# Loading x in one go, centring by a matrix product, and sending output tiles out during the last two steps

### Which function is being tuned?

```python
x = L0_attn_x
x = x + 0.5 * _L0_ffn_ref(_layernorm(x), ...)    # two layers of window attention and a gated MLP
x = x + _L0_attn_ref(_layernorm(x), ...)         # causal attention, 16 heads of 8
x = x + 0.5 * _L0_ffn_ref(_layernorm(x), ...)

def _layernorm(x, axis=-1, eps=1e-05):
    m = jnp.mean(x, axis=axis, keepdims=True)
    v = jnp.var(x, axis=axis, keepdims=True)
    return (x - m) / jnp.sqrt(v + eps)
```

### What does the change do?

All eight tiles of x are issued at once into eight places (pr and prT, which the steps use only later), and are turned through four banks; ScalarE copies the even tiles to xT and VectorE the odd ones. A matrix `cent`, the identity less 1/128, gives x minus its mean in one matrix product; Square and the last product read that from PSUM, and the subtraction on VectorE and its copy go. One ScalarE table set is loaded ahead of the first norm. The first and third norm take the even blocks first. Three large buffers are cleared by GpSimd instead of VectorE. In the last two steps of the last feed-forward block each slot turns one finished output tile and VectorE copies it to a place in qkn or t2, from where it is stored; the loops after the last step go.

```diff
+        cent = sb("cent", [P, P])
...
+        def ready_tile(cur, s):
+
+            layer0, lay, n = cur
+            return n * B + s if (layer0, lay) == (DEPTH, 2 * DEPTH) else None
+
+        def out_rows(i):
+
+            return (qkn, t2)[i // 4][:, i % 4 // 2, i % 2 * 512:(i % 2 + 1) * 512]
...
+        def x_rows(i):
+
+            return (pr, prT)[i // 4][:, i % 4 // 2, i % 2 * B:(i % 2 + 1) * B, :]
+
+        def centred_bank(p):
+
+            return (ps_qk, ps_s)[p % 4 // 2][:, p % 2, :]
+
+        EVEN_FIRST = list(range(0, BLOCKS, 2)) + list(range(1, BLOCKS, 2))
...
-            sp.dma_start(identf[:], identf_d).then_inc(const_in, 16)
+            sp.dma_start(identf[:], identf_d).then_inc(ident_in, 16)
+            for i in range(NT):
+                sp.dma_start(x_rows(i), x[:, i * P:(i + 1) * P, :].rearrange("b p d -> p b d")).then_inc(x_in[i], 16)
...
-
-            with sp.Fori(0, NT // 2) as i:
-                for u in range(2):
-                    sp.wait_ge(xt_ps, 2 * i + u + 1)
-                    sp.dma_start(prT[:, u, 0:B, :], x[:, bass.ds((2 * i + u) * P, P), :].rearrange("b p d -> p b d")).then_inc(x_in[u], 16)
...
-            with sp.Fori(0, NT // 2) as i:
-                for u in range(2):
-                    sp.wait_ge(o_sb, 2 * i + u + 3)
-                    sp.dma_start(out[:, bass.ds((2 * i + u) * P, P), :].rearrange("b p d -> p b d"), pr[:, u, 0:B, :]).then_inc(o_out[u], 16)
-            for u in range(2):
-                sp.wait_ge(o_out[u], 16 * (NT // 2 + 1))
+            for i in range(NT):
+                sp.wait_ge(o_sb, i + 1)
+                sp.dma_start(out[:, i * P:(i + 1) * P, :].rearrange("b p d -> p b d"), out_rows(i).rearrange("p (b d) -> p b d", b=B)).then_inc(o_out, 16)
+            sp.wait_ge(o_out, 16 * NT)
...
-            with pe.Fori(0, NT // 2) as i:
-                for u in range(2):
-                    pe.wait_ge(x_in[u], 16 * i + 16)
-                    pe.wait_ge(xt_sb, 2 * i + u + 1)
-                    for b in range(B):
-                        last = pe.transpose(ps_qk[:, u, b * P:(b + 1) * P], prT[:, u, b, :], identf[:])
-                    last.then_inc(xt_ps, 1)
-
-            def norm(k, src):
-
-                def mean(c):
-                    if c >= 4:
-                        pe.wait_ge(n_cen, k * BLOCKS + c - 3)
-                    pe.matmul((ps_qk, ps_s)[c % 4 // 2][:, c % 2, :], ones[:], src[:, c * CW:(c + 1) * CW],
-                              start=True, stop=True).then_inc(n_mean, 1)
-
-                def variance(c):
-                    pe.wait_ge(n_sq, k * BLOCKS + c + 1)
-                    if c >= 4:
-                        pe.wait_ge(n_log, k * BLOCKS + c - 3)
-                    pe.matmul(psr[:, c % 4, :], ones[:], chunks(t1)[:, c % 4, :], start=True, stop=True).then_inc(n_var, 1)
-
-                for c in range(4):
-                    mean(c)
-                for c in range(BLOCKS):
-                    variance(c)
-                    if c + 4 < BLOCKS:
-                        mean(c + 4)
+
+            def turn_x(i):
+
+                pe.wait_ge(x_in[i], 16)
+                if i >= 4:
+                    pe.wait_ge((xt_even, xt_odd)[i % 2], i // 2 - 1)
+                for b in range(B):
+                    last = pe.transpose(psr[:, i % 4, b * P:(b + 1) * P], x_rows(i)[:, b, :], identf[:])
+                last.then_inc(xt_ps, 1)
+
+            def centred(k, p, src, order):
+
+                if p >= 4:
+                    pe.wait_ge(n_out, 1 + k * BLOCKS + p - 3)
+                pe.matmul(centred_bank(p), cent[:], src[:, order[p] * CW:(order[p] + 1) * CW], start=True, stop=True).then_inc(n_mean, 1)
+
+            def spread(k, p):
+
+                pe.wait_ge(n_sq, k * BLOCKS + p + 1)
+                if p >= 4:
+                    pe.wait_ge(n_log, k * BLOCKS + p - 3)
+                pe.matmul(psr[:, p % 4, :], ones[:], chunks(t1)[:, p % 4, :], start=True, stop=True).then_inc(n_var, 1)
+
+            def norm(k, src, order, begun):
+
+                for p in range(begun, 4):
+                    centred(k, p, src, order)
+                for p in range(BLOCKS):
+                    spread(k, p)
+                    if p >= 2 and p + 2 < BLOCKS:
+                        centred(k, p + 2, src, order)
...
+                def turn_result(s):
+
+                    i = ready_tile(cur, s)
+                    if i is None:
+                        return
+                    need(pe, yo_done, 2 * DEPTH - 1, i, 2)
+                    if i < 2:
+                        need(pe, qkn_done, 2 * DEPTH - 1, NT - 1, B)
+                    else:
+                        pe.wait_ge(o_sb, i - 1)
+                    for b in range(B):
+                        last = pe.transpose(ps_qk[:, i % 2, b * P:(b + 1) * P], xT[:, b, i * P:(i + 1) * P], identf[:])
+                    last.then_inc(o_ps, 1)
...
-            pe.wait_ge(xt_sb, NT + 2)
-            norm(0, xf)
+                    turn_result(s)
+
+            pe.wait_ge(ident_in, 16)
+            for i in range(6):
+                turn_x(i)
+            pe.wait_ge(cent_done, 1)
+            pe.wait_ge(xt_even, 2)
+            pe.wait_ge(xt_odd, 2)
+            for p in range(4):
+                centred(0, p, xf, EVEN_FIRST)
+            for i in range(6, NT):
+                turn_x(i)
+            pe.wait_ge(xt_even, NT // 2)
+            pe.wait_ge(xt_odd, NT // 2)
+            norm(0, xf, EVEN_FIRST, 4)
...
-
-            with pe.Fori(0, NT // 2) as i:
-                for u in range(2):
-                    pe.wait_ge(o_stage, 2 * i + u + 1)
-                    pe.wait_ge(o_sb, 2 * i + u + 1)
-                    for b in range(B):
-                        last = pe.transpose(ps_qk[:, u, b * P:(b + 1) * P], prT[:, u, b, :], identf[:])
-                    last.then_inc(o_ps, 1)
...
-            for buf in (kT[:], vown[:], vprev[:]):
-                dve.memset(buf, 0.0).then_inc(memsets, 1)
...
-            def norm(k, src, dst, skewed):
-
-                def centred(c):
-                    dve.wait_ge(n_mean, k * BLOCKS + c + 1)
-                    if c >= 4:
-                        dve.wait_ge(n_out, 1 + k * BLOCKS + c - 3)
-                    dve.tensor_tensor(chunks(qkn)[:, c % 4, :], src[:, c * CW:(c + 1) * CW],
-                                      (ps_qk, ps_s)[c % 4 // 2][:, c % 2, :], ALU.subtract).then_inc(n_cen, 1)
-
-                def scaled(c):
-                    dve.wait_ge(n_rstd, k * BLOCKS + c + 1)
-                    dve.wait_ge(n_cen, k * BLOCKS + c + 1)
+            dve.wait_ge(ident_in, 16)
+            dve.tensor_tensor(cent[:], identf[:], ones[:], ALU.subtract).then_inc(cent_done, 1)
+            for i in range(1, NT, 2):
+                dve.wait_ge(xt_ps, i + 1)
+                dve.tensor_copy(xT[:, :, i * P:(i + 1) * P], psr[:, i % 4, :].rearrange("p (b t) -> p b t", b=B)).then_inc(xt_odd, 1)
+
+            def norm(k, dst, order, skewed):
+
+                for p in range(BLOCKS):
+                    c = order[p]
+                    dve.wait_ge(n_rstd, k * BLOCKS + p + 1)
                     for rows, at in ((slice(0, 64), 0), (slice(64, P), 1)) if skewed else ((slice(0, P), 1),):
                         at += c % 2 * CW
-                        last = dve.tensor_tensor(dst[rows, c // 2, at:at + CW], chunks(qkn)[rows, c % 4, :],
-                                                 chunks(t2)[rows, c % 4, :], ALU.mult)
+                        last = dve.tensor_tensor(dst[rows, c // 2, at:at + CW], centred_bank(p)[rows], chunks(t2)[rows, p % 4, :], ALU.mult)
                     last.then_inc(n_out, 1)
-
-                for c in range(4):
-                    centred(c)
-                for c in range(BLOCKS):
-                    scaled(c)
-                    if 1 <= c and c + 3 < BLOCKS:
-                        centred(c + 3)
 
...
+                def keep_result(s):
+
+                    i = ready_tile(cur, s)
+                    if i is None:
+                        return
+                    dve.wait_ge(o_ps, i + 1)
+                    dve.tensor_copy(out_rows(i), ps_qk[:, i % 2, :]).then_inc(o_sb, 1)
...
-
-            xf = xT[:, :, :].rearrange("p b t -> p (b t)")
-            dve.wait_ge(xt_sb, NT + 2)
-            norm(0, xf, y_in, True)
+                    keep_result(s)
+
+            norm(0, y_in, EVEN_FIRST, True)
             stage(0, 0)
             steps(dve, step, 0)
-            norm(1, xf, y_in, False)
+            norm(1, y_in, range(BLOCKS), False)
...
-            with dve.Fori(0, NT // 2) as i:
-                for u in range(2):
-                    dve.wait_ge(o_ps, 2 * i + u + 1)
-                    dve.tensor_scalar(prT[:, u, 0:B, :], xT[:, :, bass.ds((2 * i + u) * P, P)], 1.0, None, ALU.mult).then_inc(o_stage, 1)
...
-            with act.Fori(0, NT // 2) as i:
-                for u in range(2):
-                    act.wait_ge(xt_ps, 2 * i + u + 3)
```

(165 more changed lines are left out.)

### Where does the old version spend its time?

One profiled execution on the slowest core, in us unless ns is written; L12 is line 12 of the kernel. 1 busy time (PEld: TensorE's weight loads), 2 busy tenths in 40 slices (PEclk: granted clock), 3 DMA queues, 4 the chain that ended last, 5 costly groups with the idle time before them and its releaser, 6 DMA issues. The chain is left out here.

```text
span 2328.7 us, 46500 instructions
## 1 busy us (share of the span) xinstructions
PE 2080.2 (89%) x16800; PEld 1077.4 (46%) x16800; DVE 1658.9 (71%) x1935; ACT 1490.1 (64%) x3194; POOL 996.5 (43%) x861
## 2 busy tenths in 40 slices
PE   4589999999999876999999999868999999999996
PEld 2255555555555423334344343324555555555553
DVE  2478788887888637766666766347878888888883
ACT  4677677677777532366665666646776777677673
POOL 0376676666667404000000000008666676676660
PEclk8699999999999977699999999979999999999997
DMA  3011111111111004011110110011111111111111
GB/s 100 7 29 27 23 23 23 40 40 25 23 23 24 20 25 150 22 43 30 35 42 23 42 43 22 1 32 24 25 26 23 23 41 32 33 23 23 23 26 41
DMA packets 55790, 75.50 MB, mean 32 GB/s; under 512 B 8814, under 2 KB 28098, under 8 KB 55654
## 3 DMA queue, kind: packets, MB, share of 16 engines
q1 hardware_dynamic: 55653, 73.68, 12.3%
HBM read 30.79 MB, written 8.39 MB: 17 GB/s over the span
## 5 line engine op out<-in xcount | busy, mean ns | idle before, releaser
L1235 DVE TENSOR_REDUCE nm<-psr 128x1 f32<-128x640 f32 (+6 forms) x352 | 353.1, 1027 | 142.4 <-PE psr L862 141.1
L1576 POOL TENSOR_TENSOR t<-qkn,rope_n 128x512 f32<-128x512 f32 x256 | 396.3, 1569 | 99.8 <-DVE qkn L1048 99.8
L1563 POOL TENSOR_TENSOR pr<-pr,psum_e 128x512 f32<-128x512 f32 x256 | 261.6, 1043 | 369.6 <-DVE psum_e L1026 369.3
L1419 ACT ACTIVATE pr<-ps,nmax 128x128 f32<-128x128 f32 x1024 | 278.2, 387 | 10.5 <-DVE nmax L1076 10.1
L674 PE MATMUL ps<-wqkv_s,hs 128*128 128x512 f32 x512 | 249.1, 610 | 25.9 <-DVE hs L1007 11.8
L1407 ACT ACTIVATE prT<-psr 128x512 f32<-128x512 f32 x256 | 140.0, 596 | 195.2 <-PE psr L719 194.2
L1493 ACT ACTIVATE y_in<-ps 128x512 f32<-128x512 f32 x308 | 177.5, 597 | 130.9 <-PE ps L885 110.3
L1582 POOL TENSOR_TENSOR t<-t 128x512 f32<-128x512 f32 x128 | 221.3, 1729 | 85.4 <-DVE t L1058 76.7
L1599 POOL COPY gel<-y_att 128x256 f32<-128x256 f32 x16 | 6.4, 402 | 529.3 <-PE ps L898 529.2
L1493 ACT ACTIVATE t<-ps 128x512 f32<-128x512 f32 (+2 forms) x290 | 144.8, 529 | 114.1 <-PE ps L885 79.4
L1076 DVE TENSOR_REDUCE nmax<-ps 128x8 f32<-128x1024 f32 x128 | 155.8, 1218 | 72.2 <-PE ps L705 72.1
(11 more groups left out here) (180 smaller groups left out, 4265.9 us busy)
## 6 DMA issues: line engine op xcount, KB each, us to landing
vprev<-vown SPq DMA_DIRECT2D x260, 128.0 KB, 2.3
prT<-scratch_q SPq DMA_DIRECT2D x24, 144.0 KB
pr<-scratch_k SPq DMA_DIRECT2D x24, 144.0 KB
wqkv_s<-wqkv SPq DMA_DIRECT2D x4, 768.0 KB, 4.5
qkn<-scratch_q SPq DMA_DIRECT2D x20, 144.0 KB
vown<-scratch_k SPq DMA_DIRECT2D x20, 144.0 KB
oT<-scratch_q SPq DMA_DIRECT2D x20, 144.0 KB
qT<-scratch_k SPq DMA_DIRECT2D x20, 144.0 KB
```

Of the source, the lines that this page charges most:

```text
L1235: dve.tensor_reduce(nm[:, g % 2, heads[0]:heads[0] + len(heads), t], where[:, :, 0:(t + 1) * P] if 2 <= t < 4 else flat, axis=AX, op=ALU.m ...
L1419: last = act.activation(pr[:, u, j, :], ps_s[:, j // 4, (j % 4) * P:(j % 4 + 1) * P], ACT.Exp, bias=nmax[:, u, j:j + 1])
L1563: pool.tensor_tensor(half, half, psum_e[:, b % 2, 1, 4 * h:4 * h + 4].unsqueeze(2).broadcast_to([P, 4, P]), ALU.mult).then_inc(p_norm.sem, 1)
L1576: pool.tensor_tensor(dst, src, tab, ALU.mult).then_inc(t2_done.sem, 1)
```

### What were the times without the change?

| what | before |
|---|---|
| median of 3 runs | 2324.08 us (2323.6 to 2324.79) |
| the profiled execution, its time and its span | 2330.45 us, 2328.7 us |
| mean granted TensorE clock of the profiled execution | 0.954 |
| TensorE busy, matmuls | 2080.2 us (89%) |
| VectorE busy | 1658.9 us (71%) |
| ScalarE busy | 1490.1 us (64%) |
| GpSimd busy | 996.5 us (43%) |
| first weighing of values (L735) in two successive slots of the last step but one | at 2263.40 and 2272.67 us |

### What happened to the run time?

New time over old: 0.9689, so faster.

| what | before | after |
|---|---|---|
| median of 4 runs each | 2324.43 us (2323.6 to 2325.74) | 2252.68 us (2250.0 to 2254.68) |
| ratio after to before | | 0.9689 (95% interval 0.9677 to 0.970) |
| span of the profiled execution | 2328.7 us | 2248.1 us |
| mean granted TensorE clock of it | 0.954 | 0.970 |
| TensorE, VectorE, ScalarE busy | 89%, 71%, 64% | 92%, 73%, 65% |

What follows compares the result with a forecast made beforehand. Where the change acts, the prediction saw a serial chain, not one full engine: three norms, the load before, the result's turn after. Savings 40 (start) + 2 (first step) + 14 (norms two, three) + 8 (end) = 64; 2324 - 64 = 2260 us, range 2246 to 2274.

Steps and rivals of the forecast that it cites:

- 22.5 forecast for the table loads: First norm and first step: sixteen table loads (20.5 us) removed, and two more, some 2 us.
- 8 for the end: After the last write of xT: 15.4 us fall to about 5, turns cost some 2 back, 8 saved.
- two more in the first step: First step after the first norm: it loses two table loads, some 2 us.
- The first staged tile near 40 us: Start through the first norm: first tile staged near 40 us instead of 80.27, 40 us saved.
- tiles in place at 13: Start: with all of x loaded at once, its tiles are in place by about 13 us.
- eight blocks of 2.05: First norm: each block costs ScalarE's three functions, about 2.05 us, VectorE's 1.39 beside them; eight take 16.5 us.
- ends of 4: First norm: 4 us allowed for its ends, besides the eight blocks.
- 14 us were forecast, 7 each: Norms two and three: four middle blocks fall from 4.1 to about 2.1 us, ends shorten a little; 14 us together.
- middle blocks of 4.1 us: Norms two and three before the change: a middle block taken as 6.7 - 2.6 = 4.1 us, without table loads.
- The forecast's worry: Short norms: if TensorE stays at its slow clock, they keep their time; no chance given.
- The way to slower: Last two steps: VectorE's waits for turns hold all eight slots by 9.3 us, 74 us lost, 2334 us; slower 0.02.

### Why was the prediction right, and where its sizes were off?

**The main cause.** The kernel takes 71.75 us less because the serial stretches outside the long pipeline were shortened, most of all the way from the start to the first staged tile, which fell from 80.27 to 34.70 us. The largest single part is that ScalarE no longer reloads its tables in the first norm: with one table set loaded ahead, and nothing else changed, the kernel took 2299.49 us, 25.1 less. With the centring by a matrix product as well it took 2277.95 us, 21.5 less again. The new loading alone saved 14.4 us, in part because the first turn no longer waits for the clears of the large buffers (4.42 us, not 11.07); the new end alone saved 9.0 us. The four add up to 70.0 of the 71.75 us, so the parts hardly help or hinder each other; the rest is less than the 3 to 4 us by which each of these runs is uncertain.

**The sum.** 2260 us were forecast, between 2246 and 2274, and 2252.68 measured: 64 us forecast, 71.75 gained. By the timed parts, 22.5 forecast for the table loads became 25.1; 8 for the end became 9.0; the 33.5 left for the loading, the pace of the first norm and the other two norms became 35.9 (14.4 and 21.5). Each of the three was somewhat small, by no more than its uncertainty, and no gain was lost on the way. Inside them some steps were further off, as the following parts show.

**The table loads.** The prediction put sixteen loads of 1.28 us on the chain (20.5 us) and two more in the first step (2 us). That was right in kind: two loads less shortened a block of the first norm from 6.75 to 4.04 us, so 1.35 us for each, as without a load between them Ln begins while Square still runs. The 17 loads fewer in the run with the table set alone make 23 us at that price. About 2 of its 25.1 us are something else: the third norm, whose code that run did not touch, lost 2.5 us in the trace. The Trainium skill, "ScalarE: Activation LUTs", section "What ACT_TABLE_LOAD costs", gives 1283 ns for the load and about 2.66 us for a switch with its drain. The load's own time agrees with the 1.28 us of the trace; the switch does not, and the 1.35 us measured per load decide.

**The first staged tile near 40 us.** It came at 34.70 us. The forecast added tiles in place at 13, eight blocks of 2.05 and ends of 4, which leaves some 6.5 of the 40 us for the first four products at a slow clock. Two of these terms were mis-sized. Tiles and first products together were over at 16.5 us, not 19.5: the products took 4.21 us (10.69 to 14.90), and with the new loading alone the tiles were in place at 12.9. And a block, taken as ScalarE's three functions one after another, took 1.72 us on average: Exp starts 0.49 us after Square and Ln 0.52 us after Exp, though Square and Exp take 0.60 and 0.62; over eight blocks that is 2.6 us. The forecast also lacked ScalarE's one table load of 1.28 us between its last copy and the first Square. In before the first four products took 6.63 us, but with the old loading they took between 5.15 and 6.63 in five traces. The granted clock reads 1.00 of 2.4 GHz while they ran, before and after, so the clock record does not show this difference; over the whole first norm it reads 0.65 before and 0.93 after.

**What the centring did.** The prediction said that ScalarE waits for VectorE's product and subtraction, and that the change takes the subtraction away. The wait was right. But the subtraction's time was not the point: with the subtraction kept and only issued ahead of the current product, in place of behind it, the kernel took 2281.71 us, so 17.8 of the 21.5 us came back by order alone. In the kernel before, VectorE's subtraction for a later block, which Square of that block needs, stood behind the product of the current one, so VectorE and ScalarE took turns (with the table set loaded, 1.93 and 2.17 us of waiting in each 4.04 us block). The matrix product breaks this ring too, as Square then waits for no VectorE work of its own block. Where the remaining 3.8 us come from stays open.

**Norms two and three.** 14 us were forecast, 7 each, although four blocks shortened from 4.1 to 2.1 us make 8 by themselves. In the traces the second lost 7.6 us and the third 10.8. Of the third's, 2.5 are not the centring's: with the table set alone that norm, its code as before, already took 29.04 us instead of 31.54, because its first four products took 3.70 us, against 6.20 in before and 5.5 with the loading or the end alone. No run shows what the table set has to do with that. The centring took off another 8.3 us. The forecast took middle blocks of 4.1 us for both; the second norm's, which multiplies in one piece of 0.69 us, took 3.2, and 1.72 after.

The forecast's worry was that TensorE stays at its slow clock and the norms keep their time. They did not: the granted clock rose from 0.77 to 0.92 of 2.4 GHz in the second norm, while TensorE's products went from 21.37 us of 29.20 to 18.39 of 21.60, and from 0.72 to 1.00 in the third, with 19.47 us of 31.50 before and 14.90 of 20.00 after. The first four products of the second norm stayed slow, 5.40 us before and after (granted clock 0.72 and 0.69). The first products behind that norm took 3.51 us before and 1.96 after, which is 1.6 of the second norm's 7.6 us. The Trainium skill, "TensorE: Matmul & The Clock Gate", section "Part 1: The HAM clock gate", says that "the default state is throttled, and activity releases the throttle". The traces of the norms agree: the clock is higher where TensorE is busy for more of the stretch.

**The first step.** Two us were forecast for two table loads. Between the first and the second staged tile the traces show 38.18 us before and 33.49 after, 4.7 less; 2.5 of them lie ahead of the first normalised product, where the loads were. Most of the rest is a stretch near 107 us of before: from 32 score products to the second staged tile it took 11.16 us, and 9.53 after. The products themselves took 1.99 us there (granted clock 0.61 around them), and 1.10 after (1.00).

**The end.** 8 us were forecast, 10 gained and 2 lost to the turns. The new end alone brought 9.0 us; behind the start of the last write of xT 5.04 of 16.1 us are left, with two copies and two stores where the forecast had one of each, and the last two steps lost at most 0.8 us (from the last staged tile to that write 96.53 us before, 97.34 after). The way to slower, that VectorE waits a slot of 9.3 us for each turn, did not come about: a slot of the last step but one is 9.27 us long before and 9.63 after.

### What carries over to other kernels?

In a long pipeline at full load, the places to look for microseconds are the serial stretches at its ends and seams: follow one block from one engine to the next, and name what the in-order program puts between a result and its next user. If two engines show idle times that end with each other, look for work of a later block that stands behind the current one, and move it ahead: here that alone brought 17.8 of the 21.5 us of the new algorithm. Count the table loads of ScalarE before the functions: loaded once, a set that holds Ln, Exp, Square and Copy took the place of the first norm's sixteen loads, and the kernel took 25.1 us less.

### What did the runs show of the hardware that was not expected?

Independent functions of ScalarE overlap: in the new norm a Square of 0.60 us at 27.50 is followed by an Exp at 27.99 us. A function that uses the result of the one ahead does not: with the table set alone, an Ln of 0.67 us began at 47.67 us, and the Exp that reads it at 48.38 us. So the times of rows, added up, were too long a price for a block.

GpSimd cleared the large buffers nearly as fast as VectorE had: 2.66 us for 128 x 3072 values and 1.80 us for 128 x 2048, where VectorE took 2.62 and 1.76 us.
